# Graph attention on eight cores: the heads' vectors as pairs of rows, graph 0 centred only and scaled behind its products, and new orders on all engines

## The chip, the cores and the metric

The kernel runs on the 8 cores of one Trainium2 chip. Each core takes 4 of the 32 graphs and all weights, and no core waits for another. The metric is the device time of the slowest core in microseconds, as the median of several runs.

## The reference, cut to what matters

```python
# x: [32, 256, 256], adj: [256, 256]; per core 4 graphs
h = relu(layernorm(x))
def gat(x, W, a, slope):                      # per head
    Wh = x @ W
    e = leaky(Wh @ a[:O] [:, None] + Wh @ a[O:] [None, :], slope)
    return softmax(where(adj > 0, e, -1e9)) @ Wh
h = concat([elu(gat(h, W_heads[i], a_heads[i], 0.01)) for i in range(4)])   # 4 heads of 256
o = elu(gat(h, W_out, a_out, 0.01))
y = relu(o @ w1 + b1) @ w2 + b2 + o
x = x + layernorm(y) * gamma + beta
h = relu(layernorm(x))
x = x + concat([gat(h, W, a, 0.2), h @ W])    # W: [256, 128]
```

layernorm subtracts the mean and divides by sqrt(var + 1e-5) over the 256 features.

## The kernel before

A core's four graphs are g0 to g3; a graph is a tile of 128 partitions by two halves (m0, m1) of 128 nodes by 256 features. Every instruction belongs to a named step ("whole 0 1", "scores h2"), and five tables, TENSOR, SCALAR, VECTOR, GPSIMD and SYNC, say at which place of which engine's queue each step stands for each of the four graphs. `run` issues the steps in that order; each engine works strictly through its own list, and the steps wait for one another by counted semaphores (`Done`). PLACE gives each TensorE step its PSUM bank; a step also waits (`freed`) for the last reader of the bank's former use. So the orders are written out by hand in the tables, and nothing is reordered at run time.

A graph's steps are: `stats x`, `aggregate x`, `var_eps x` on VectorE, the power -1/2 of the variance on GpSimd (`rsqrt x`, L873), `norm_x` (L1389), the transposes `turn_x` (L1569), the copies that apply the ReLU, the products with the heads' weights, then per head `row` (L1491, the transposed row of scores), `scores` (L961), `mask_and_min` (L1262), `exps` (L968), `invert`, `scale`, `turn` (L1510), the product `attend`, and `elu_exps`, `clip`, `elus`; the merging layer (`merge`, `row merge`, ..., `attend merge`); `ffn_up`, `ffn_down`; `stats y`, `gamma_y` (L1368), `make_x1` (L1380), the second layer norm (`stats x1` ... `norm_x1`), `turn_x1` (L1668), `x1_keep`, the last layer (`last_values` L1679, `row last`, ..., `attend last` L1531), `last_result` (L1437), `second_half`, and the stores by SyncE (L832). In graph 3 the steps behind the merge are cut into halves m0 and m1, to shorten the end of the kernel.

Graphs 1 to 3 go through the heads in split precision: each operand is held as a high fp32r part and a low one, and `three` (L1466) issues three fp32r products. Graph 0 goes in whole f32: `whole i m` (L1580) multiplies half m with the raw weights of head pair i (24 products of 256 columns are ahead of `fcol`), and `fcol` (L1592) multiplies with the folded vectors.

The folded vectors are W a for each head and side: 16 VectorE reductions (`fold_heads`, L1139) of the raw weights with the attention vector, which must stand in all partitions. `spread_a` (L1474) puts it there: a product of a row of ones with the head's row of `a_rows`, K = 1, f32, 512 columns, into a bank. `a_rows` holds head h in partition 32h and is loaded from ScalarE's queue. SyncE's queue loads graph 0's x first, then the four heads' weights (256 KB each), the other graphs and the rest.

`keep_clock i` issues IDLE_PRODUCTS[i] products of ones with ones that nobody reads. Before: 5 at the start, 1 behind `turn_x m1`, 5 ahead of `attend last` of graph 2. In the trace an f32 product is two instructions.

Of the kernel before, what the change touches and what calls it, by code (L numbers as in the profile page):

```python
# [17 lines left out]
F32 = mybir.dt.float32  # L18
# [6 lines left out]
P = 128  # L25
# [4 lines left out]
IDLE_PRODUCTS = (5, 1, 5)  # L30
# [5 lines left out]
    "spread_a 2": (1,),  # L36
    "spread_a 1": (2,),
    "spread_a 0": (3,),
    "spread_a 3": (4,),
    "turn_x m1": (5, None, None, None),  # L40
    "keep_clock 1": (6,),
    "whole 0 1": (7,),
    "turn_x m0": (8, None, None, None),
    "whole 1 1": (9,),
    "whole 0 0": (10,),
    "fcol": (11, None, None, None),
    "row h2": (12, 41, 53, 71),
    "row h1": (13, 26, 46, 75),
    "row h3": (14, 27, 55, 74),
    "row h0": (15, 33, 48, 70),  # L50
    "turn_x": (None, 16, 24, 52),
    "whole 1 0": (17,),
    "values 2": (None, 18, 37, 60),
    "values 5": (None, 19, 39, 63),
    "values 3": (None, 20, 44, 57),
    "values 4": (None, 21, 40, 61),
    "values 1": (None, 22, 34, 62),
    "turn h2": (23, 54, 68, 84),
    "turn h3": (25, 43, 77, 90),
    "attend h2": (28, 59, 73, 94),  # L60
    "turn h1": (29, 38, 65, 91),
    "attend h3": (30, 47, 81, 97),
    "turn h0": (31, 49, 69, 82),
    "values 0": (None, 32, 42, 66),
    "attend h1": (35, 45, 72, 95),
    "attend h0": (36, 56, 79, 86),
    "merge 1": (50, 78, 88, 101),
    "merge 0": (51, 76, 87, 102),
    "row merge": (58, 85, 92, 104),
    "turn merge": (64, 89, 98, None),  # L70
    "attend merge": (67, 93, 100, None),
    "ffn_up": (80, 96, 103, None),
    "ffn_down": (83, 99, 106, None),
    "turn_x1": (105, 107, 122, None),
    "turn merge m0": (None, None, None, 108),
    "last_values 0": (109, 115, 125, 132),
    "last_values 1": (110, 114, 127, 133),
    "turn merge m1": (None, None, None, 111),
    "attend merge m0": (None, None, None, 112),
    "attend merge m1": (None, None, None, 113),  # L80
    "row last": (116, 118, 130, 134),
    "ffn_up m0": (None, None, None, 117),
    "ffn_up m1": (None, None, None, 119),
    "ffn_down m0": (None, None, None, 120),
    "ffn_down m1": (None, None, None, 121),
    "turn last": (123, 124, 135, None),
    "attend last": (126, 128, 137, None),
    "turn_x1 m0": (None, None, None, 129),
    "turn_x1 m1": (None, None, None, 131),
    "keep_clock 2": (136,),  # L90
    "turn last m1": (None, None, None, 138),
    "turn last m0": (None, None, None, 139),
    "attend last m1": (None, None, None, 140),
    "attend last m0": (None, None, None, 141),
}
# [1629 lines left out]
```

## Time and profile before

| | us |
|---|---|
| median of 3 runs | 141.55 |
| the runs | 140.79, 141.55, 141.92 |
| span of the profiled execution, slowest core (core 6) | 140.0 |
| spans of its eight cores | 137.8 (core 0) to 140.0 (core 6) |
| TensorE busy | 133.0 (95% of the span) |
| VectorE, ScalarE, GpSimd busy | 117.4, 108.6, 28.4 |
| most that the DMA queues moved in one fortieth of the span | 311 GB/s |

The profiled execution is known by its span, from a core's first to its last instruction. A run's time is that of the slowest core with what lies around its span; the runs lie 0.8 to 1.9 us above this span. Busy shares are averages over the whole span, over stages with different limits.

### The profile page before, as it was taken

The page shows a single profiled execution, that of the slowest core. Times are in us where ns is not written, and L with a number is a line of the kernel's source. Part 1 is how long each engine was busy: PE and PEld are TensorE (multiplying, and loading weights), DVE is VectorE, ACT ScalarE, POOL GpSimd, SP SyncE. Part 2 cuts the span into 40 slices and gives each one's busy share as a digit, 9 for nine tenths or more (in the row PEclk, how much of TensorE's full clock was granted, in tenths as well). Part 3 has the DMA queues.
Part 4 walks back from the last instruction along what each step waited for, and adds up shares of the span by engine and source line. Part 5 has one row for each costly group of instructions (what it writes and reads, how often), then busy time and mean ns, then how long its engine had stood idle before and what let it go on. Part 6 is the DMA issues. An engine that isn't in the chain of part 4 may idle for free.

```text
span 140.0 us, 3015 instructions; the slowest of 8 cores (137.8 to 140.0 us)
## 1 busy us (share of the span) xinstructions
PE 133.0 (95%) x914; PEld 122.6 (88%) x914; DVE 117.4 (84%) x432; ACT 108.6 (78%) x296; POOL 28.4 (20%) x39
## 2 busy tenths in 40 slices
PE   7699899999999999999999999999999999999682
PEld 6178889989999999998999989999989989978481
DVE  0698399999999989899999599797989759998862
ACT  4044399999999999998989899968944387994760
POOL 2345604030197100002000000005033101135000
PEclk9999999999999999999999999999999999999998
DMA  4999876100000000000000000000000000000114
GB/s 113 208 300 311 201 93 81 51 2 0 2 0 5 0 0 0 5 0 2 5 2 0 0 0 5 0 0 0 0 5 0 2 2 0 5 0 0 75 75 150
DMA packets 5062, 5.95 MB, mean 43 GB/s; under 512 B 948, under 2 KB 3380, under 8 KB 5048
## 3 DMA queue, kind: packets, MB, share of 16 engines
q1 hardware_dynamic: 5040, 5.77, 17.1%
q8 instruction: 7, 0.11, 0.4%
q14 instruction: 7, 0.06, 0.1%
q10 hardware_dynamic: 8, 0.01, 0.0%
HBM read 4.73 MB, written 1.05 MB: 41 GB/s over the span
## 4 chain that ended last, share of the span: by engine, by line
PE 87%; DVE 5%; DMA 3%; issue 2%; ACT 1%; POOL 0%; POOLq 0%; DVEq 0%; ACTq 0%
PE ps L1466 41%; PE ps L1510 7%; PE ps L1580 7%; PE ps L1635 5%; PE ps L1538 5%; PE ps L1550 5%; PE ps L1656 4%; PE ps L1491 4%; DMA x_in<-in_x 3%; PE ps L1569 2%; PE ps L1679 2%; PE ps L1531 1%; PE ps L1650 1%; PE ps L1668 1%; DVE stats_x L1238 1%
## 5 line engine op out<-in xcount | busy, mean ns | idle before, releaser
L1466 PE MATMUL ps<-Wo_lo,cat_hi 128*128 128x258 f32 x64 | 18.5, 290 | 0.0
L1466 PE MATMUL ps<-Wo_hi,cat_hi 128*128 128x258 f32 x64 | 18.1, 283 | 0.0
L1466 PE MATMUL ps<-Wo_hi,cat_lo 128*128 128x258 f32 x64 | 18.1, 282 | 0.0
L968 ACT ACTIVATE work<-work,row_min_h 128x256 f32<-128x256 f32 x32 | 16.4, 538 | 0.4 <-DVE row_min_h L1262 0.4
L1002 ACT ACTIVATE work<-ps 128x512 f32<-128x512 f32 (+1 forms) x21 | 12.2, 581 | 4.2 <-PE ps L1538 3.0
L1303 DVE SCALAR_TENSOR_TENSOR work<-work,ps 128x512 f32<-128x512 f32 (+1 forms) x21 | 13.6, 653 | 0.9 <-ACT work L1008 0.8
L1466 PE MATMUL ps<-probsT_lo,val_hi 128*128 128x256 f32 x48 | 14.3, 298 | 0.0
L1262 DVE CUSTOM_DVE_ANT_0 work<-work,mask_first 128x256 f32<-128x256 f32 x36 | 13.6, 418 | 0.3 <-ACT work L961 0.3
L961 ACT ACTIVATE work<-ps,fcol_heads 128x256 f32<-128x256 f32 x32 | 13.4, 495 | 0.5 <-PE ps L1491 0.5
L1466 PE MATMUL ps<-probsT_hi,val_lo 128*128 128x256 f32 x48 | 13.4, 279 | 0.0
L1466 PE MATMUL ps<-probsT_hi,val_hi 128*128 128x256 f32 x48 | 13.4, 279 | 0.0
L1466 PE MATMUL ps<-Wv_lo,hT_hi 128*128 128x344 f32 x36 | 12.3, 342 | 0.0
L1466 PEld LDWEIGHTS ps<-Wo_lo,cat_hi 128*128 128x128 f32 x64 | 12.1, 190 | 0.0
L1466 PEld LDWEIGHTS ps<-Wo_hi,cat_lo 128*128 128x128 f32 x64 | 12.1, 189 | 0.0
L873 POOL TENSOR_TENSOR rstd_x<-var_eps_x,half_neg 128x2 f32<-128x2 f32 (+1 forms) x10 | 6.7, 672 | 26.5 <-DVE var_eps_x L1253 26.5
L1466 PEld LDWEIGHTS ps<-Wo_hi,cat_hi 128*128 128x128 f32 x64 | 12.1, 189 | 0.0
L1510 PE MATMUL ps<-ident,work 128*128 128x128 f32 x80 | 11.8, 274 | 0.1
L1466 PE MATMUL ps<-Wv_hi,hT_hi 128*128 128x344 f32 x36 | 11.5, 320 | 0.0
L1466 PE MATMUL ps<-Wv_hi,hT_lo 128*128 128x344 f32 x36 | 11.5, 319 | 0.0
L873 POOL TENSOR_TENSOR rstd_y<-var_eps_y,half_neg 128x2 f32<-128x2 f32 (+1 forms) x5 | 3.2, 639 | 39.3 <-DVE var_eps_y L1253 39.3
L842 POOL TENSOR_TENSOR cat_lo<-work,cat_hi 128x512 fp32r<-128x512 f32 x4 | 5.2, 1311 | 25.7 <-ACT cat_hi L912 24.8
L1510 PEld LDWEIGHTS ps<-ident,work 128*128 128x128 f32 x80 | 9.3, 141 | 1.2 <-issue 0.3
(152 smaller groups left out, 398.5 us busy)
## 6 DMA issues: line engine op xcount, KB each, us to landing
x_in<-in_x SPq DMA_DIRECT2D x4, 256.0 KB, 6.8
work<-in_L_gnn_W_heads SPq DMA_DIRECT2D x4, 256.0 KB, 5.4
work<-in_L_gnn_W_out SPq DMA_DIRECT2D x3, 256.0 KB, 7.5
out<-x_in SPq DMA_DIRECT2D x3, 256.0 KB, 2.0
adj_sb<-in_adj SPq DMA_DIRECT2D x1, 256.0 KB, 7.3
y_centred<-in_L_gnn_W_out SPq DMA_DIRECT2D x1, 256.0 KB, 9.3
late<-in_L_gnn_a_out SPq DMA_DIRECT2D x1, 256.0 KB, 9.4
Wu<-in_L_gnn_w SPq DMA_DIRECT2D x1, 256.0 KB, 8.1
```

Source lines behind the costliest of these rows:

```text
L873: nc.gpsimd.tensor_tensor(rstd[n][:, g, at], var_eps[n][:, g, at], half_neg[:, at], ALU.pow).then_inc(ln_rstd.on["pool"], 1)
L961: nc.scalar.activation(probs_of(n, g)[:, m, :], src, ACT.Prelu, bias=col[:, m, u.head:u.head + 1], alpha=u.slope).then_inc(scored.on["act" ...
L968: nc.scalar.activation(probs_of(n, g)[:, m, :], probs_of(n, g)[:, m, :], ACT.Exp, scale=-1.0, bias=row_min[n][:, g, m:m + 1], accum_out=ro ...
L1002: nc.scalar.activation(elu_from(n)[:, :, nodes(m)], attended_in(n, g, m), ACT.Exp).then_inc(elu_exp.on["act"], 1)
L1262: nc.vector.tensor_tensor_reduce(probs_of(n, g)[:, m, :], probs_of(n, g)[:, m, :], mask[:, m, :], -1.0, 3e38, ALU.add, ALU.min, row_min[n] ...
L1303: nc.vector.scalar_tensor_tensor(out=part, in0=part, scalar=-1.0 if by_act else 1.0, in1=attended_in(n, g, m), op0=ALU.mult, op1=ALU.max). ...
L1466: ins = nc.tensor.matmul(out_ap, l, r, start=first and i == 0, stop=final and i == 2)
L1510: last = nc.tensor.transpose(to, probs_of(n, g)[:, at, j * P:(j + 1) * P], ident[:])
L1538: last = nc.tensor.matmul(to[:, k, :], merge_vals[g % 2][:, j, k * P:(k + 1) * P], probsT_one[n][g % 2][:, j, nodes(m)], start=j == 0, sto ...
L1550: last = nc.tensor.matmul(to[:, k, :], val_whole[:, j, c:c + P], probsT_whole(n)[:, j, :], start=j == 0, stop=j == M - 1)
L1580: last = nc.tensor.matmul(bank(f"whole {i} {m}", 0)[:, h * D:(h + 1) * D], hT_whole[:, k, m * P:(m + 1) * P], raw_pairs[i][:, h, k, :], st ...
L1635: last = nc.tensor.matmul(to[:, d, :], Wu[:, k, d * P:(d + 1) * P], elu_from("merge")[:, k, nodes(m)], start=k == 0 and d == 0, stop=k == ...
```

## The change

*Vectors.* `a_rows` is cleared first (VectorE), then loaded twice: head h in partition 32h from ScalarE's queue and in 32h + 1 from SyncE's, behind head 0's weights. A new step `high_a` on ScalarE rounds all of it to fp32r (`a_part`), and `split_a` on VectorE writes less_high * a_part + a_rows, with less_high -1 in partitions 32h and 0 elsewhere: the low part in the first row of the pair, the rounded vector in the second. `spread_a` multiplies two rows of ones with the pair, one fp32r product in place of one f32 product.

*Graph 0.* `centre_x` in place of `norm_x` subtracts the mean only, ahead of the ReLU and the products; the factor rstd is positive, so it passes the ReLU. It is applied in `whole_keep` (ScalarE and VectorE alike) and in `fcol_keep` (`fcol` before). `var_eps x` and `rsqrt x` stay.

*Orders.* All tables, PLACE and TURN_PLACE are new. At the start TensorE has `keep_clock 0` (7 products), `keep_clock 1` (3, once x has landed), `turn_x m1`, `keep_clock 2` (1), the four spreads, `turn_x m0`, then the `whole` steps; before, `turn_x m0` stood behind the first `whole`. The 5 products that stood ahead of `attend last g2` are now `keep_clock 3`, the last step of all. From GpSimd to VectorE go `w_lo 0 1`, `second_half g1`, `split_lo h0 g3`, `split_lo h2 g3`; from ScalarE to VectorE `scale merge m1 g3`, `add_b2 m1 g3`, `add_b2 g2` and several `scale`, `clip` and `split_hi` steps; the other way `clip merge m1 g3`, `turn_hi last m0 g3` and six more `clip` and `split_hi`. The stores keep their order (g0, g1, g2, g3's m1, g3's m0).

Near the end, in order, before and after:

```
VectorE before: second_half g0, add_b2 m0, mask last g0, norm_x1 g2, mask last g1, stats y m0, aggregate y m0,
  var_eps y m0, gamma_y m0, stats y m1, make_x1 m0, aggregate y m1, var_eps y m1, stats x1 m0, gamma_y m1,
  aggregate x1 m0, make_x1 m1, ..., norm_x1 m0, invert last g0, norm_x1 m1, last_result g0, x1_keep m1,
  mask last g2, second_half g2, invert last g1, last_result g1, second_half g3, mask last g3, inverts,
  last_result g2, turn_hi last m0, last_result m1, last_result m0
VectorE after: second_half g0, var_eps x1 g2, elus merge m1, add_b2 m1, add_b2 m0, mask last g0, norm_x1 g2,
  mask last g1, stats y m0, aggregate y m0, var_eps y m0, gamma_y m0, stats y m1, make_x1 m0, aggregate y m1,
  invert last g1, invert last g0, var_eps y m1, stats x1 m0, gamma_y m1, aggregate x1 m0, make_x1 m1, ...,
  norm_x1 m0, norm_x1 m1, mask last g2, x1_keep m1, second_half g1, g2, g3, mask last g3, invert last g2,
  last_result g1, last_result g0, inverts of g3, last_result g2, last_result m0, last_result m1
ScalarE before: ..., ffn_relu m1, exps last g0, exps last g1, x1_keep g2, ..., last_keep 0 g3, last_keep 1 g3,
  exps last g2, scores last g3, turn_hi last g2, exps last g3, turn_hi last m1
ScalarE after: ..., ffn_relu m1, exps last g0, x1_keep g2, exps last g1, ..., exps last g2, last_keep 0 g3,
  last_keep 1 g3, turn_hi last g2, scores last g3, exps last g3, turn_hi last m0, turn_hi last m1
```

The rest of the diff, cut:

```diff
-IDLE_PRODUCTS = (5, 1, 5)
+IDLE_PRODUCTS = (7, 3, 1, 5)
...
             for h in range(H):
+                if h == 1:
+                    sp.wait_ge(rows_cleared, 1)
+                    load(a_rows[1:P:P // H, :], a_heads, loaded_a)
...
             def whole_keep(i, m):
+                act.wait_ge(*ln_rstd.half("rsqrt x", 0, m))
                 act.wait_ge(*whole_made.whole(f"whole {i} {m}", 0))
-                hi_copy(val_whole[:, m, 2 * i * D:2 * (i + 1) * D], bank(f"whole {i} {m}", 0), whole_kept)
+                nc.scalar.activation(val_whole[:, m, 2 * i * D:2 * (i + 1) * D], bank(f"whole {i} {m}", 0), ACT.Identity,
+                                     scale=rstd["x"][:, 0, m:m + 1]).then_inc(whole_kept.on["act"], 1)
...
+            def high_a():
+                act.wait_ge(loaded_a, 32)
+                hi_copy(a_part[:], a_rows[:], a_high)
+            act.wait_ge(rows_cleared, 1)
             load(a_rows[0:P:P // H, :], a_heads, loaded_a)
...
+            def split_a():
+                dve.wait_ge(*a_high.whole("high_a", 0))
+                nc.vector.scalar_tensor_tensor(out=a_split[:], in0=a_part[:].bitcast(F32), scalar=less_high[:, 0:1], in1=a_rows[:],
+                                               op0=ALU.mult, op1=ALU.add).then_inc(a_divided.on["dve"], 1)
...
+            def centre_x(g, m):
+                dve.wait_ge(*ln_chain.whole(ln_name("aggregate", "x", m), g))
+                dve.nop(nofuse=True)
+                nc.vector.tensor_scalar(xn[g % 2][:, m, :], x_in[g][:, m, :], moments["x"][:, g, m, 0:1], None,
+                                        ALU.subtract).then_inc(xn_done.on["dve"], 1)
...
+            nc.vector.memset(a_rows[:], 0.0).then_inc(rows_cleared, 1)
+            nc.vector.memset(less_high[:], 0.0).then_inc(set_up_dve, 1)
...
             def keep_clock(i):
                 freed(pe, f"keep_clock {i}", 0)
+                if i == 1:
+                    pe.wait_ge(x_loaded[0], 16)
...
             def spread_a(h):
-                quarter = slice(P // H * h, P // H * h + 1)
+                pair = slice(P // H * h, P // H * h + 2)
                 freed(pe, f"spread_a {h}", 0)
-                pe.wait_ge(loaded_a, 16)
-                nc.tensor.matmul(bank(f"spread_a {h}", 0), ones[quarter, :], a_rows[quarter, :], start=True, stop=True
+                pe.wait_ge(*a_divided.whole("split_a", 0))
+                nc.tensor.matmul(bank(f"spread_a {h}", 0), ones[pair, :].bitcast(F32R), a_split[pair, :], start=True, stop=True
                                  ).then_inc(a_spread.on["pe"], 1)
```

## Rows read from the trace of the kernel before

**Rows 1.** Windows, core 6: busy us and instructions per engine, PEclk, DMA share, GB/s.
```profile
17.30:123.20 105.90, 105.90 (x768) 1.00 0.06 9
...
119.00:123.20 4.20, 4.20 (x36) 3.99 (x34) 4.14 (x20) 4.00 (x15) 0.69 (x1) 1.00 0.01 4
```

**Rows 2.** Chain that ended last, core 6: start us, us, what.
```profile
46.72 5.76 PE ps L1466 x48
...
123.26 0.44 DVE stats_y L1238
...
137.46 0.35 DVE x_in L1437
```

**Rows 3.** Timeline, core 6, TensorE: start us, us of the group, line, out<-in, count.
```profile
4.23 2.09 PE L1474 MATMUL ps<-a_rows,ones 1*128 1x512 f32 x8 [0.75 <-DMA a_rows<-in_L_gnn_a_heads]
6.85 0.67 PE L1569 MATMUL ps<-ident,xn 128*128 128x128 f32 x2 [0.53 <-DVE xn L1389]
...
8.04 3.75 PE L1580 MATMUL ps<-work,h1T 128*128 128x256 f32 x8
11.59 0.63 PE L1569 MATMUL ps<-ident,xn 128*128 128x128 f32 x2
12.01 4.08 PE L1580 MATMUL ps<-work,h1T 128*128 128x256 f32 x16
15.93 0.95 PE L1592 MATMUL ps<-fold,h1T 128*128 128x8 f32 x8
```

**Rows 4.** Timeline, core 0, TensorE.
```profile
6.92 3.12 PE L1580 MATMUL ps<-work,h1T 128*128 128x256 f32 x8
...
10.10 3.62 PE L1580 MATMUL ps<-work,h1T 128*128 128x256 f32 x16
13.56 0.95 PE L1592 MATMUL ps<-fold,h1T 128*128 128x8 f32 x8
```

**Rows 5.** Timeline, core 6, VectorE at the start.
```profile
4.57 0.43 DVE L1238 BATCH_NORM_STATS2 stats_x<-x_in 128x6 f32<-128x256 f32 x1 [4.57 <-DMA x_in<-in_x]
5.10 0.18 DVE L1246 BATCH_NORM_AGGREGATE moments_x<-stats_x 128x2 f32<-128x6 f32 x1
...
6.29 0.41 DVE L1389 TENSOR_SCALAR xn<-x_in,moments_x,rstd_x 128x256 f32<-128x256 f32 x1
...
12.41 0.75 DVE L1238 BATCH_NORM_STATS2 stats_x<-x_in 128x6 f32<-128x256 f32 x2
```

**Rows 6.** DMA issues, core 6, those from 1.12 to 1.2: KB, us to landing.
```profile
work<-in_L_gnn_W_heads SPq DMA_DIRECT2D x1, 256.0 KB, 3.7
```

**Rows 7.** Costs of 128x512: a page group (busy, mean ns), a timeline row.
```profile
L1303 DVE SCALAR_TENSOR_TENSOR work<-work,ps 128x512 f32<-128x512 f32 (+1 forms) x21 | 13.6, 653 | 0.9 <-ACT work L1008 0.8
...
7.84 1.14 ACT L912 ACTIVATE Wv_hi<-work 128x512 fp32r<-128x512 f32 x2
```

**Rows 8.** Timeline, core 6, the tail: VectorE, ScalarE, GpSimd.
```profile
124.59 0.53 ACT L968 ACTIVATE probs_last<-probs_last,row_min_last 128x256 f32<-128x256 f32 x1
...
124.77 0.69 POOL L888 TENSOR_TENSOR x_in<-last_vals,x_in 128x256 f32<-128x256 f32 x1
...
125.01 0.72 DVE L1380 SCALAR_TENSOR_TENSOR x_in<-val_whole,rstd_y,x_in 128x256 f32<-128x256 f32 x1
...
125.86 0.15 DVE L1253 TENSOR_SCALAR var_eps_y<-moments_y 128x1 f32<-128x1 f32 x1
...
126.87 0.48 DVE L1380 SCALAR_TENSOR_TENSOR x_in<-val_whole,rstd_y,x_in 128x256 f32<-128x256 f32 x1
```

**Rows 9.** Core 6, the end: TensorE's timeline; line 832 (ns to issue, us to land).
```profile
135.20 0.62 PE L1510 MATMUL ps<-ident,probs_last 128*128 128x128 f32 x4
...
136.24 1.13 PE L1531 MATMUL ps<-last_vals,probsT_last 128*128 128x128 f32 x8 [0.41 <-ACT probsT_last L912]
...
L832 SPq DMA_DIRECT2D out<-x_in x5: 332/344/360, 130.2 to 137.9; - x5
...
DMA to landing us min/median/max: 1.7/2.0/2.1
```

More of the change, by code:

```diff
@@ L156 @@
[L156 to L167 removed]
+    "w_hi 0 1": (6,),
@@ L288 @@
-    "invert last m0": (None, None, None, 241),
-    "invert last m1": (None, None, None, 243),
-    "turn_hi last m0": (None, None, None, 245),
-    "last_result m1": (None, None, None, 246),
-    "last_result m0": (None, None, None, 247),
+    "stats x m0": (1, None, None, None),
+    "aggregate x m1": (2, None, None, None),
+    "centre_x m1": (3, None, None, None),
+    "split_a": (4,),
+    "aggregate x m0": (5, None, None, None),
+    "var_eps x m0": (6, None, None, None),
+    "centre_x m0": (7, None, None, None),
@@ new lines @@
+    "aggregate y": (163, 191, 213, None),
+    "var_eps y": (164, 195, 214, None),
+    "gamma_y": (168, 196, 215, None),
+    "make_x1": (170, 198, 216, None),
+    "stats x1": (171, 201, 217, None),
+    "aggregate x1": (173, 202, 219, None),
+    "clip merge": (None, 175, 197, None),
+    "var_eps x1": (182, 205, 221, None),
+    "fold_last": (199,),
+    "norm_x1": (203, 206, 226, None),
+    "add_b2": (None, None, 204, None),
+    "invert merge m0": (None, None, None, 208),
+    "scale merge m0": (None, None, None, 209),
@@ new lines @@
+    "invert merge m1": (None, None, None, 211),
+    "scale merge m1": (None, None, None, 212),
+    "elus merge m0": (None, None, None, 218),
+    "second_half": (220, 250, 251, 252),
+    "elus merge m1": (None, None, None, 222),
+    "add_b2 m1": (None, None, None, 223),
+    "add_b2 m0": (None, None, None, 224),
+    "mask_and_min last": (225, 227, 248, 253),
+    "stats y m0": (None, None, None, 228),
+    "aggregate y m0": (None, None, None, 229),
+    "var_eps y m0": (None, None, None, 230),
@@ L293 @@
+    "aggregate x1 m1": (None, None, None, 244),
+    "var_eps x1 m1": (None, None, None, 245),
+    "norm_x1 m0": (None, None, None, 246),
+    "norm_x1 m1": (None, None, None, 247),
+    "x1_keep m1": (None, None, None, 249),
+    "last_result": (256, 255, 259, None),
+    "invert last m0": (None, None, None, 257),
+    "invert last m1": (None, None, None, 258),
+    "last_result m0": (None, None, None, 260),
+    "last_result m1": (None, None, None, 261),
 }
@@ L375 @@
[L375 to L387 removed]
+    "keep_clock 0": (1,),
@@ new lines @@
+    "keep_clock 1": (7,),
+    "turn_x m1": (6, None, None, None),
+    "keep_clock 2": (1,),
+    "spread_a 0": (3,),
+    "spread_a 3": (1,),
+    "spread_a 2": (0,),
+    "spread_a 1": (2,),
+    "turn_x m0": (4, None, None, None),
+    "whole 0 1": (7,),
+    "whole 1 1": (5,),
+    "whole 0 0": (4,),
+    "fcol": (6, None, None, None),
+    "row h2": (4, 3, 4, 1),
+    "row h1": (1, 1, 0, 1),
+    "row h3": (7, 2, 2, 7),
+    "row h0": (5, 2, 5, 2),
+    "turn_x": (None, 3, 2, 4),
+    "whole 1 0": (2,),
```

648 lines of the change are left out of this document (307 added, 341 removed).

## The prediction

> **What bounds the kernel now.** I read the windows of the slowest core first. From 17.3 to 123.2 us TensorE is busy 105.90 of 105.90 us [rows 1]: there its work alone sets the time, and the change gives it the same products to do. The chain of waits agrees: it is TensorE without a gap until 123.24, then VectorE with `stats y m0` of graph 3 and a ladder of short steps over all engines to the end [rows 2]. So only two stretches can move: the start, to `fcol`, and the tail, from 123.2.
>
> The start counts in full. Span less the start of `fcol` (L1592) is 140.0 - 15.93 = 124.1 us on core 6 and 137.8 - 13.56 = 124.2 us on core 0 [rows 3, 4]. The cores differ only in when `fcol` begins. Two things set that. One is W, the start of the first `whole`: 8.04 on core 6, 6.92 on core 0. The other is TensorE's clock: the granted-clock column reads 1.00 also here, but the spacing of the products shows the two levels. Eight products of L1580 last 3.75 us on core 6 (424 ns apart with the last one's tail, 1.2 GHz), sixteen last 3.62 us on core 0 (216 ns apart, 2.4 GHz) [rows 3, 4]. With L the moment of the rise, fcol = W + 24 x 0.216 + 0.2 (`turn_x m0`) + (L - W) / 2. Core 6's sixteen last 4.08 instead of 3.62, so some two of them are slow and L is about 13.0: 8.04 + 5.4 + 2.5 = 15.9, as the row has it. On core 0 the first eight take 3.12 instead of 3.75, three are fast, L is about 9.4: 6.92 + 5.4 + 1.25 = 13.6.
>
> **The start, part by part.** Core 6. *Centring only.* Before, `norm_x m1` runs from 6.29, behind stats, aggregate, var_eps, the second half's three steps, and a power on GpSimd [rows 5]. After: both stats (0.75 for a pair, from 4.57: to 5.3), aggregate 0.18 with a handover to 5.55, another handover of 0.1, centring 0.41: ready at 6.05, 0.65 earlier than 6.70. `turn_x m1` then starts at 6.2 instead of 6.85. The power stays, but its reader is now the copy behind the products, which before starts at 13.6: covered by 6 us. The scaled copies on ScalarE and VectorE are the same instructions with a factor: nothing.
>
> *Pairs of rows.* New: a clearing of 128 x 512 and small memsets on VectorE, idle until 4.57: hidden. The first load waits for the clearing and the second stands behind head 0, which is issued at 1.15 and lands 3.7 later, at 4.85 [rows 6]; SP's queue is held by one more issue, some 0.4 us, ahead of head 1, and head 1 is needed only at W: hidden. Then `high_a` on ScalarE, 0.57 (two in 1.14 [rows 7]), from 4.95 to 5.5; `split_a` on VectorE, of a size with L1303's 0.65 [rows 7], stands behind `centre_x m1`: 6.0 to 6.6. Everything behind it on VectorE waits: aggregate, var_eps, `centre_x m0` (0.2 + 0.2 + 0.4) end at 7.4, and `turn_x m0` can't start before 7.5. On core 0, where x lands 1.1 earlier and the vectors hardly do, this path binds.
>
> *The spread.* Before, four f32 products of 512 columns take 2.09 us together, while TensorE has nothing else [rows 3]. After, one fp32r pass each. At the fast level 48 fp32r products of 258 columns take 5.76 us, 0.12 each [rows 2], so 512 take 0.24, or 0.48 at the slow level. Bounds: 0.5 if the four overlap as before, 1.9 if they follow one another. A single f32 product of 512 columns is worth two of L1580's pairs, 1.7 us at 424 ns, and four took 2.09: they overlapped, each on its own rows. I take 0.5.
>
> TensorE's order after is `turn_x m1` (6.2, 0.47), one idle product (two instructions of 128 columns like the two of `turn_x m0`, 0.42, to 7.1), spread (to 7.6), `turn_x m0` (0.42, as from 11.59 to 12.01 [rows 3]), first `whole` at W = 8.0. So W hardly moves; the gain is that `turn_x m0` is no longer between the products: fcol = 8.0 + 5.2 + (L - 8.0) / 2. With L still 13.0 that is 15.7, 0.25 earlier. If L moves with the beginning of dense work (6.85 to 6.2: L 12.35) it is 15.4, 0.55 earlier; if the short spread, with two rows of weights, counts as a pause and L moves with its end (7.6: L 13.75), it is 16.1, 0.15 later. I take the middle of the first two, **-0.4**. VectorE's sixteen folds move from 6.62..12.41 to about 7.5..13.1, before TensorE's 15.6: hidden. On core 0, whose `fcol` begins at 13.56, that cover is thin; it is not the core that sets the time.
>
> **The middle.** New orders, and `w_lo 0 1` goes from GpSimd to VectorE (about 0.65). VectorE's steps stand one behind another there, so some wait may open; none can close, since TensorE has no idle time [rows 1]. From 0 to +0.5; I take **0**, since each product I followed from 18 to 30 us had its operands within 0.1 us.
>
> **The tail, from 123.2.** (a) VectorE ahead of `stats y m0`: `scale merge m1` (0.35) and `add_b2 m1` (two parts of 128 columns, 0.4) come to it, `clip m1` (0.3) leaves, and it was busy nearly without a gap: 0 to +0.5, I take +0.2. (b) `second_half g1` leaves GpSimd, where it runs 124.77 to 125.46 beside `make_x1 m0`, which lasts 0.72 where its twin lasts 0.48 [rows 8]: -0.24. (c) `invert last g1` and `g0` now stand ahead of `var_eps y m1` on VectorE, and behind them seven steps of the chain. They need `exps last g1`, which ScalarE now runs after `exps last g0` and `x1_keep g2`: from 124.75 at the earliest, two of 0.53 [rows 8], to 125.85, later by what ScalarE is late. VectorE comes there at 125.6. With two inversions (0.15, one shadowed) `var_eps y m1` moves from 125.86 to about 126.15: +0.3, bounds +0.15 (no wait) and +1.0 (ScalarE 0.5 behind). (d) At the end the half m0 of graph 3 goes first and its transposes start before the second exponential ends. Now both halves' transposes (135.20), copies and products (136.24, 1.13) stand between, and the last `last_result` starts at 137.46 [rows 2, 9]. After, only the second half's transposes (0.4), copy (0.4) and products (0.6) do: -0.6. But SP's order is still m1, then m0, so the last store waits for another issue, 0.34 [rows 9]: -0.25 net. (e) The five products of `keep_clock` before `attend last g2` move behind everything, beside the last store, which takes 1.7 to land [rows 9]: at most -0.1, and I take 0. (f) `last_result g0` and `g1` go behind `mask_and_min last g3`, so three stores of 256 KB and two halves leave in one burst from 135.3: 1.05 MB at the 311 GB/s of the start's fastest slice need 3.4 us. Their first bytes move at 136.2 at the latest, so at that rate they are through by 139.6, where the last would land by 139.5 by itself: +0.1, bounds 0 and +0.5. Sum +0.2 - 0.24 + 0.3 - 0.25 + 0.1 = **+0.1**, bounds -0.5 and +1.6.
>
> Sum: -0.4 + 0 + 0.1 = -0.3 on the profiled span of 140.0, which is 0.8 to 1.9 us below the three runs (140.79 to 141.92). What lies around the span, and the drawing of the slowest core, I carry over: 141.55 - 0.3 = **141.2 us**. A measurement here tells about 1%, 1.4 us, from no change.
>
> **Rivals.** *The clock rises earlier* (0.20). Idle products now run to 3.95, and three more from x's landing, 4.57 to 5.85, then a gap of 0.35 to `turn_x m1`. Before, the gap was 6.32 to 6.85 and 2 us of one-row products preceded it. If this counts as unbroken work from 4.6, L is 4.6 + 6.15 = 10.75, fcol 8.0 + 5.2 + 1.4 = 14.6: -1.3 at the start, 140.3 us in all. For it: nearly all of TensorE's time from 4.6 on is then filled. Against: the pause of 0.35 remains, and on core 6 the one-row products and the product in a row before 8.04 did not bring the rise before 13.0.
> The Trainium skill (TensorE: Matmul & The Clock Gate, What's actually happening) says that the slow clock is the default and activity releases it; by that rule this rival is the outcome, 140.3 us. The trace agrees in that each core read begins slow and rises once.
>
> *VectorE's queue behind one exponential* (0.13), the slower side: (c) at its upper bound and (a) at +0.4, since ScalarE carries `x1_keep g1` and `clip m1` into the same stretch. Then the tail is +0.4 - 0.24 + 1.0 - 0.25 + 0.1 = +1.0; with a start at -0.1 the time is 142.4. It decides once `exps last g1` ends after 126.3. For it: VectorE is in order, and ScalarE is busy 4.00 and VectorE 4.14 of 4.20 us from 119.0 to 123.2 [rows 1]. Against: an exponential pair moved by one step is all that the order asks.
>
> *No gain at the start* (0.22): W is set by `split_a` and the spread instead of by the power, and L moves with the spread's end. Start +0.15, tail +0.1: 141.8. For it: W is 8.0 against 8.04 by my own count. The pairs of rows would then do what they say (a short spread) where nobody waited.
>
> My forecast has 0.45. The range leaves out a fifth at the ends: 139.9 to 142.3. Faster by over 1% (below 140.1) needs the clock rival nearly whole, with some of the forecast's lower edge: 0.19. Slower by over 1% (above 143.0): the queue rival with a bare wait in the middle, 0.10. Within 1%: 0.71.
>
> **What would show it.** In the trace after: `centre_x m1` begins 1.0 us after x lands, against 1.7 for `norm_x m1`; four fp32r spreads in about 0.5 us; the first `whole` within 0.2 of 3.45 us after x lands; TensorE again without idle time from `row` to `ffn_down m0`, and span less fcol's start at 124.0 to 124.5; `var_eps y m1` waiting for `exps last g1`; the two last stores 0.35 apart. The prediction is wrong if span less fcol leaves 123.5 to 125, if L comes less than 5 us after x lands on all cores, or if the four spreads take over 1 us.

## The result, and the profile after

The kernel after: 157.7 us as the median of 6 runs (158.09, 157.65, 157.76, 142.99, 157.92, 144.62), the kernel before 141.37 beside it. In four of the six, two or four cores hold a granted clock of 0.81 from about 12 us to the end; such a run is called disturbed here, and it stays in the median, since how often it comes turned out to depend on the kernel. The other two runs give a ratio of 1.0177 to the kernel before (1.0132 to 1.0221). In a second set of 6, on another occasion, one run of six was disturbed, the median was 142.60 and the ratio 1.0086 (1.0059 to 1.0113). So the kernel is slower also where nothing is disturbed, by 0.9 to 1.8%. Predicted was 141.2 us, with 142.3 as upper end.

The cores of the profiled execution (157.65 us), span and mean clock:

```profile
core 0: 140.6 us, clock 0.988
core 1: 140.2 us, clock 0.988
core 2: 138.7 us, clock 0.999
core 3: 140.9 us, clock 0.988
core 4: 155.9 us, clock 0.827
...
core 7: 155.9 us, clock 0.827
```

There are three kinds of core: one at 1.00, three at 0.988, four at 0.827 (means over the span). The windows (us of the window, busy us and count per engine, PEclk) of a core of each kind show when its clock is short:

```profile
core 0: us, PE busy (x) PEld busy (x) DVE busy (x) ACT busy (x) POOL busy (x), PEclk, DMA share, GB/s
...
8.00:12.00 4.00, 4.00 (x13) 3.26 (x13) 4.00 (x25) 2.40 (x5) 4.00 (x5) 0.59 1.00 296
12.00:16.00 4.00, 3.85 (x23) 3.40 (x21) 2.28 (x14) 1.96 (x3) 1.29 (x2) 1.00 1.00 198
...
core 2: us, PE busy (x) PEld busy (x) DVE busy (x) ACT busy (x) POOL busy (x), PEclk, DMA share, GB/s
...
8.00:12.00 4.00, 4.00 (x20) 3.56 (x21) 4.00 (x25) 2.54 (x6) 3.97 (x5) 1.00 1.03 341
...
15.00:121.00 106.00, 105.92 (x772) 101.46 (x772) 101.61 (x361) 87.18 (x243) 15.67 (x18) 1.00 0.07 14
...
core 4: us, PE busy (x) PEld busy (x) DVE busy (x) ACT busy (x) POOL busy (x), PEclk, DMA share, GB/s
...
12.00:16.00 4.00, 3.57 (x22) 3.20 (x21) 3.54 (x20) 2.23 (x4) 1.62 (x2) 0.83 0.98 188
16.00:20.00 4.00, 4.00 (x23) 3.67 (x22) 3.97 (x18) 4.00 (x13) 0.93 (x1) 0.81 0.90 222
20.00:123.00 103.00, 103.00 (x653) 98.86 (x653) 88.63 (x299) 74.71 (x200) 13.11 (x15) 0.81 0.04 7
```

Core 0 falls back to the low level once, between 8 and 12 us, and does 13 matmuls there where core 2 does 20. Core 4 works at 1.00 until about 12 us, then at 0.81 to the end: 653 matmuls in 103 us. Neither was in the trace of before, whose clock rose once, late, and stayed up until the last products. The middle is as it was: TensorE busy 105.92 of 106.0 us on core 2, against 105.90 of 105.90 [rows 1].

Core 2's timeline answers to [rows 3, 4, 5] and, at its end, to [rows 8, 9]:

```profile
0.98 4.65 PE L1510 MATMUL ps<-ones 128*128 128x128 f32 x20 [0.98 <-POOL ones L908]
5.56 0.48 PE L1619 MATMUL ps<-ident,xn 128*128 128x128 f32 x2
5.88 0.39 PE L1510 MATMUL ps<-ones 128*128 128x128 f32 x2
7.19 0.51 PE L1524 MATMUL ps<-a_split,ones 2*128 2x512 f32 x4 [0.93 <-DVE a_split L1171]
7.84 0.48 PE L1619 MATMUL ps<-ident,xn 128*128 128x128 f32 x2
8.15 5.35 PE L1630 MATMUL ps<-work,h1T 128*128 128x256 f32 x24
13.42 1.03 PE L1642 MATMUL ps<-fold,h1T 128*128 128x8 f32 x8
...
5.07 0.35 DVE L1419 TENSOR_SCALAR xn<-x_in,moments_x 128x256 f32<-128x256 f32 x1
6.38 0.75 DVE L1171 SCALAR_TENSOR_TENSOR a_split<-a_part,less_high,a_rows 128x512 fp32r<-128x512 f32 x1 [0.96 <-ACT a_part L923]
...
5.72 0.63 ACT L923 ACTIVATE a_part<-a_rows 128x512 fp32r<-128x512 f32 x1 [1.66 <-DMA a_rows<-in_L_gnn_a_heads]
...
133.48 0.85 DVE L1475 SCALAR_TENSOR_TENSOR x_in<-ps,row_rec_last,x_in 128x128 f32<-128x128 f32 x2 [0.48 <-issue]
...
134.39 1.38 PE L1510 MATMUL ps<-ones 128*128 128x128 f32 x10 [0.50 <-DVE x_in L1475]
```

The clock is up at 5.56: `turn_x m1` takes 0.48 where it took 0.67 [rows 3]. The pair's second load, issued at 1.63 behind two loads of 256 KB, landed at 5.70, 4.07 later; TensorE, its clock already up, waits 0.93 us for `split_a` ahead of the spreads. `fcol` begins at 13.42, earlier than on any core before (13.56 to 15.93). Yet span less `fcol` is 125.3, not 124.1. The last result ends at 134.33, the span at 138.7: 4.4 us, against 2.2 before. The DMA view of 132 to 139 us, in 40 slices, shows what lies there:

```profile
GB/s 0 0 0 0 0 0 0 140 421 339 433 340 398 374 374 375 363 363 456 305 328 316 316 258 12 12 12 23 23 18 23 23 23 18 0 0 0 0 0 0
...
q8 instruction: 1, 0.02, 0.8%
...
out<-x_in SPq DMA_DIRECT2D x2, 128.0 KB, 2.8
```

At 136.2 us nearly all of the stores is through; then a trickle of 12 to 23 GB/s lasts 1.7 us more, in a stretch where queue q8 has loaded one piece of instructions. The halves' stores land in 2.8 us, against 1.7 [rows 9]. That piece is one more than before. The profile's pages of before and after, in this order (pieces, MB, share of 16 engines):

```profile
q8 instruction: 7, 0.11, 0.4%
...
q8 instruction: 8, 0.13, 0.3%
```

### The profile page after: what moved, and what is told of

The parts are those of the page before. It is cut to its first block, busy times and chain, and to the rows that moved or that the text cites. A ratio compares the mean times of both kernels' runs of the same rounds, so it can differ in the third digit from the quotient of the medians.

```text
span 155.9 us, 3052 instructions; the slowest of 8 cores (138.7 to 155.9 us)
## 1 busy us (share of the span) xinstructions
PE 149.6 (96%) x920; PEld 140.2 (90%) x920; DVE 124.3 (80%) x457; ACT 105.9 (68%) x283; POOL 24.2 (16%) x35
## 4 chain that ended last, share of the span: by engine, by line
PE 90%; DMA 3%; DVE 2%; ACT 1%; issue 1%; SPq 1%; DVEq 0%; ACTq 0%
PE ps L1516 41%; PE ps L1560 8%; PE ps L1588 5%; PE ps L1685 5%; PE ps L1706 5%; PE ps L1600 5%; PE ps L1630 5%; PE ps L1541 4%; PE ps L1729 3%; PE ps L1581 3%; DMA a_rows<-in_L_gnn_a_heads 3%; PE ps L1700 1%; PE ps L1619 1%; PE ps L1510 1%; PE ps L1718 1%
## 5 line engine op out<-in xcount | busy, mean ns | idle before, releaser
L1516 PE MATMUL ps<-Wo_lo,cat_hi 128*128 128x258 f32 x64 | 20.2, 316 | 0.0
L1516 PE MATMUL ps<-Wo_hi,cat_hi 128*128 128x258 f32 x64 | 19.5, 304 | 0.0
L1516 PE MATMUL ps<-probsT_lo,val_hi 128*128 128x256 f32 x48 | 15.5, 323 | 0.0
L1516 PE MATMUL ps<-probsT_hi,val_hi 128*128 128x256 f32 x48 | 14.6, 305 | 0.0
L1516 PE MATMUL ps<-probsT_hi,val_lo 128*128 128x256 f32 x48 | 14.6, 305 | 0.0
L1334 DVE SCALAR_TENSOR_TENSOR work<-work,ps 128x512 f32<-128x512 f32 (+1 forms) x21 | 13.7, 654 | 0.5 <-ACT work L1021 0.3
L1516 PEld LDWEIGHTS ps<-Wo_hi,cat_lo 128*128 128x128 f32 x64 | 14.0, 219 | 0.1
L1516 PEld LDWEIGHTS ps<-Wo_lo,cat_hi 128*128 128x128 f32 x64 | 14.0, 219 | 0.1
L1516 PEld LDWEIGHTS ps<-Wo_hi,cat_hi 128*128 128x128 f32 x64 | 14.0, 219 | 0.0
L1516 PE MATMUL ps<-Wv_lo,hT_hi 128*128 128x344 f32 x36 | 13.9, 385 | 0.0
L1560 PE MATMUL ps<-ident,work 128*128 128x128 f32 x80 | 13.6, 305 | 0.0
L1560 PEld LDWEIGHTS ps<-ident,work 128*128 128x128 f32 x80 | 11.0, 156 | 0.7
L1128 DVE TENSOR_TENSOR probsT_lo<-ps,probsT_hi 128x512 fp32r<-128x512 f32 x12 | 8.2, 685 | 3.1 <-ACT probsT_hi L923 3.0
L923 ACT ACTIVATE merge_vals<-ps 128x258 f32<-128x258 f32 x8 | 3.0, 391 | 11.2 <-PE ps L1516 11.2
```

The source lines that it names most:

```text
L1128: nc.vector.tensor_tensor(lo, src, hi.bitcast(F32), ALU.subtract).then_inc(finished, 1)
L1334: nc.vector.scalar_tensor_tensor(out=part, in0=part, scalar=-1.0 if by_act else 1.0, in1=attended_in(n, g, m), op0=ALU.mult, op1=ALU.max). ...
L1516: ins = nc.tensor.matmul(out_ap, l, r, start=first and i == 0, stop=final and i == 2)
L1560: last = nc.tensor.transpose(to, probs_of(n, g)[:, at, j * P:(j + 1) * P], ident[:])
```

## The experiments

18 experiments ran; e16 repeats the kernel after, e17 repeats e2. "Late rise" means that the clock rises in the first `whole` products or later, as before; "early", that it has risen ahead of them. Fallen: cores at a mean clock of 0.95 to 0.988, of all cores and runs, those at 0.81 included (the fallen of e12 are another thing: in its profiled execution the core of the lowest clock has its first `whole` products at full speed and the low level in its last microseconds). q8: pieces of instructions that this queue loaded. `fcol` and span less `fcol` are means over the profiled execution's cores with a clock of 0.99 or more.

| run | idle products | rise | disturbed runs | fallen | q8 | fcol | span - fcol | median us |
|---|---|---|---|---|---|---|---|---|
| before | 5,1,5 | late | 3 of 136 | 0 of 1040 | 7 | 14.5 | 124.16 | 141.2 |
| e4 old start, new orders | 5,1,5 | late | 0 of 12 | 0 of 96 | 7 | 14.5 | 123.75 | 140.85 |
| e1 after, fewer idle | 5,0,1,5 | late | 0 of 9 | 0 of 72 | 7 | 15.1 | 123.89 | 141.87 |
| e7 same, pair first | 5,0,1,5 | late | 0 of 12 | 0 of 96 | 7 | 14.7 | 123.83 | 141.25 |
| e10, e11 old start, new end | 5,1,5; 5,1,0 | late | 0 of 18 | 0 of 144 | 7 | 14.6, 14.4 | 123.69, 123.21 | 141.16, 140.50 |
| e5, e9 before, with nops | 5,1,5 | late | 0 of 24 | 0 of 192 | 7 | 14.6, 14.7 | 124.23, 124.20 | 141.37, 141.44 |
| e14 before, narrow products | 5 and 10 narrow,1,5 | late | 0 of 6 | 4 of 48 | 8 | 18.1 | 124.89 | 145.70 |
| after, e16 the same | 7,3,1,5 | early | 5 of 12 | 40 of 96 | 8 | 13.2 | 125.36 | 157.7, 142.60 |
| e6 after, none at the end | 7,3,1,0 | early | 9 of 14 | 42 of 112 | 7 | 13.0 | 123.81 | 156.10 |
| e2, e17 after, pair first | 7,3,1,5 | early | 22 of 28 | 24 of 224 | 8 | 12.4 | 125.40 | 156.82, 156.99 |
| e15 same, stage broken | 7,3,1,5 | early | 0 of 12 | 9 of 96 | 8 | 12.7 | 125.38 | 141.20 |
| e18 same, new end | 7,3,1,0 | early | 3 of 6 | 2 of 48 | 7 | 12.7 | 123.19 | 146.74 |
| e3, e12 old start, more idle | 12,1,5; 12,1,0 | early | 1 of 25 | 12 of 200 | 8 | 13.7, 13.4 | 124.96, 125.54 | 141.57, 141.65 |
| e13 same, ten idle | 10,0,0 | either | 0 of 12 | 11 of 96 | 7 | 14.1 | 123.28 | 141.52 |
| e8 as e3, stage unbroken | 12,1,5 | early | 0 of 6 | 25 of 48 | 8 | 14.0 | 125.05 | 142.97 |

### First four: where do the slow clocks come from?

e1_fewer_idle:

```diff
-IDLE_PRODUCTS = (7, 3, 1, 5)
+IDLE_PRODUCTS = (5, 0, 1, 5)
```

> The kernel after, with 5 idle products at the start in place of 7 and none behind x's landing in place of 3. It computes the same. In the kernel after TensorE's clock rises at 5 to 7.5 us, 4 of 6 runs then hold a die or a pair of cores at a granted clock of 0.81 from about 14 us to the end (157.7 us), and the other two (143.0, 144.6) have cores at 0.97 to 0.99. Theory 1 (the early rise is what the limiter answers): the rise comes at 9 us or later, as before, no run stands above 146 us, all cores show a mean clock of 1.00, and the time is 141.0 to 142.5. Theory 2 (TensorE's wait ahead of the spreads after an early rise brings it): the same here, since the rise comes behind that wait. Theory 3 (the new orders behind fcol bring it): still more than half of the runs above 150 us. Theory 4 (chance of these six runs): as the kernel before, none or one run of five above 146.

141.87 us, 1.0046 (1.0029 to 1.0064), none of 9 runs disturbed, no core below 0.999. Five idle products fewer at the start made the difference: they put the rise back into the `whole` products.

e2_pair_first, `if h == 1:` ahead of the pair's load becomes `if h == 0:`:

> The kernel after, with the vectors' second load issued ahead of head 0's weights in place of behind them. It computes the same. The load then lands at about 4.6 us in place of 5.7, the wait of 0.5 to 1.6 us ahead of the four spreads goes or halves, and the first product with head weights starts at 7.5 in place of 8.2 us. Theory 2 (the wait after the early rise brings the lower clock): no core below 1.00, no run above 146, and 139.5 to 141 us. Theory 1 (the early rise itself): most runs still at 150 to 158 us, and in the others cores at 0.97 to 0.99. Theory 3 (orders): as theory 1.

The wait goes (spreads at 6.0 to 6.4 us on seven cores), and 10 of 14 runs are disturbed, at 156.7 to 157.1. So the wait isn't what brings the 0.81. It may have to do with the fallen cores: of the cores not at 0.81, 14 of 66 fell here, against 23 of 38 in the first runs of after. The one fallen core of the profiled execution is the one whose spreads came last, at 7.09.

e3_before_idle, the kernel before with IDLE_PRODUCTS = (12, 1, 5):

> The kernel before with 12 idle products at the start in place of 5, so that TensorE works from 1.0 to about 5.6 us and the clock rises at about 5 us. Nothing else differs from the kernel before. Theory 1: the kernel before then shows what the kernel after shows: more than half of the runs at 150 to 158 us with a die or a pair of cores at 0.81, and cores at 0.97 to 0.99 in the rest. Theory 2: little of it, since behind the spreads there is hardly a wait: 139 to 140.5 us, since fcol starts 1 to 3 us earlier. Theory 3 and chance: no disturbed run, 139 to 140.5 us.

One run in 13 disturbed (158.32, die 1), the rest at 140.7 to 141.9. `fcol` came 0.8 us earlier, and nothing of it reached the time: 1.0018. Span less `fcol` is 124.3 to 124.4 on four cores and 125.4 to 125.9 on four.

e4_orders_only, the kernel before with all tables and banks of after behind `fcol`:

> The kernel before as far as fcol (its norm, its f32 spreads of one row, its idle products), with the kernel after's orders, banks and division of the engines behind fcol, to the end. It computes the same. Theories 1 and 2: no core below 1.00 and no run above 146 us; span less the start of fcol is 125.3 in place of 124.1 (the tail of the new orders), so 142.3 to 143.0. Theory 3: more than half of the runs at 150 to 158 us. By my prediction's own sum, the tail would be +0.1, 141.6.

140.85 us, 0.9981 (0.9963 to 0.9999): the orders are a small gain. All eight cores have 123.5 to 124.0. This refutes my expectation of 125.3 as "the tail of the new orders".

An early rise makes the 0.81 far more frequent in the kernel after. It isn't necessary: the kernel before, with its late rise, has it in 3 of 136 runs, and the eight experiments with a late rise in none of 81. It isn't sufficient either, as e3 shows. Over all runs with an early rise, those with the start of the kernel after are disturbed in 39 of 72 and those with the start of the kernel before in 1 of 43 (e3, e8, e12, and e13, where not every core rose early). So it takes something of the new start as well, and which part of it was not isolated.

### The loss at the end

What e3, e2 and after share, and e1 and e4 lack, is an eighth piece on q8. In e3 the same program shows both outcomes. On cores 0, 2, 3 and 7 the eighth piece comes 1.0 to 1.7 us behind the end of the span, and span less `fcol` is 124.3 to 124.4; on the other four it lies among the last stores, and it is 125.4 to 125.9. The view of 134 to 141 us, core 0 (span 137.3) and then core 1 (span 139.7); core 0's lone 94 at 138.2 is the piece:

```profile
GB/s 0 246 374 374 374 129 0 0 47 328 322 164 357 264 18 0 0 0 0 0 0 0 0 0 94 0 0 0 0 0 0 0 0 0 0 0 0 0 0 0
out<-x_in SPq DMA_DIRECT2D x2, 128.0 KB, 1.8
...
GB/s 0 0 0 0 0 0 0 0 12 269 480 363 316 59 0 0 123 322 246 35 12 12 29 252 363 147 29 23 0 0 0 0 0 0 0 0 0 0 0 0
out<-x_in SPq DMA_DIRECT2D x2, 128.0 KB, 2.7
```

e5_nops put 28 instructions `pe.nop(nofuse=True)` ahead of the first idle product of the kernel before, e9_more_nops 100:

> The kernel before with 28 instructions that do nothing ahead of TensorE's first idle product, where TensorE waits anyway; everything else is as before. In the traces so far, all cores whose queue q8 of instruction loads has 8 entries (the kernel after, its twin with the pair's load first, the kernel before with 12 idle products) end 1.3 to 1.5 us later behind the last result than those with 7. Theory F (TensorE's program has grown past a load of instructions, and the last piece is fetched at the end, beside or behind the stores): q8 has 8 entries, the 8th lands in the last 15 us, and span less the start of fcol goes from 124.1 to 125.3, the time to 142.3 to 142.8. Rival (it was the idle work of those kernels, or the stores, and the load is a bystander): the time stays at 141.2.

> The kernel before with 100 instructions that do nothing ahead of TensorE's first idle product. With 28 of them queue q8 still had 7 entries and the time did not move (141.37), so that test did not reach what it was to test. Theory F: now q8 has 8 entries, and last result to end grows from 2.2 by 1.3 us or so; the nops themselves may move the first idle products by 1 to 4 us, so the time is read by span less the start of fcol: 125.4 in place of 124.1. Rival (the entry is a bystander): 8 entries and 124.1. If q8 stays at 7, the queue doesn't count TensorE's instructions.

Both inconclusive: 141.37 and 141.44 us, 7 pieces, and no record in the trace shows that TensorE got the nops. So they did not reach what they were to test. e6_no_last_idle, the kernel after with IDLE_PRODUCTS = (7, 3, 1, 0):

> The kernel after without the 5 idle products that are its last step (11 in all, as in the kernel before). Theory F: q8 has 7 entries, the span of undisturbed cores (clock 1.00) falls from 138.7 to about 137.4, last result to end from 4.36 to 2.9 us, and undisturbed runs are at 140 to 141.5. Rival (five stores in one burst cost it all): last result to end stays at 4 us or more. The early rise of the clock is kept, so theory 1 of the first experiments expects most runs at 150 to 157 us.

The undisturbed cores have spans of 136.4 to 137.0 and 123.7 to 123.9 of span less `fcol`: 1.5 us less. q8 has 7 pieces. In the DMA view of core 2, 130 to 137 us, the trickle is gone although five stores leave in one burst as before:

```profile
GB/s 0 0 0 0 0 0 0 0 0 0 0 0 0 0 0 0 70 351 374 386 386 363 374 386 375 375 386 374 375 316 340 357 322 82 0 0 0 0 0 0
...
out<-x_in SPq DMA_DIRECT2D x2, 128.0 KB, 2.2
```

9 of 14 runs are disturbed; the undisturbed ones, 140.5 to 141.9, are set by fallen cores (42 of 112). That the 5 products at the end were not themselves the cost is told by e1, which has them and 123.9. e14_narrow_products lengthens TensorE's program by products without work, in the kernel before:

```diff
+                for _ in range(10 if i == 0 else 0):
+                    nc.tensor.matmul(spare[:, 0:1], ones[:], ones[:, 0:1], start=True, stop=True)
```

> The kernel before with 10 more f32 products at the start, of one column each, behind the 5 idle ones, in time that TensorE waits anyway. They add as many instructions as 10 idle products and hardly any work. Theory F: q8 has 8 entries, the last two stores land in 2.5 us or more in place of 1.7, span less the start of fcol is 125.2 in place of 124.1 and the time 142.2 to 142.7. If the piece of instructions hits a moment without stores, 124.1 and 141.3 with 8 entries. If it is the idle work and not the length: 7 entries and 141.3.

8 pieces, as expected. 20 instructions of one column took 4.26 us, 213 ns each, nearly as long as 128 columns, so they were no free work: `fcol` moved to 17.2 to 18.7 and the time to 145.7. One of its 6 runs, at 148.63, has the four cores of a die at 0.954 to 0.961. Span less `fcol` is 124.2 to 124.3 on three cores, up to 125.9 on the others. Core 4 (124.3) has its last stores landing in 1.9 us; on core 0 (125.3) they land in 3.0, and its DMA view of 136 to 144 us shows how long q8's piece took there:

```profile
q8 instruction: 1, 0.02, 1.3%
...
out<-x_in SPq DMA_DIRECT2D x2, 128.0 KB, 3.0
```

1.3% of 16 engines over 8 us is 1.7 us on one engine, for 16 KB (my working: 0.013 x 16 x 8). On core 4 the same view has 0.8%, 1.0 us, and nothing was late. So an eighth piece among the stores costs from nothing to 1.7 us; behind the end it costs nothing. A likely reason is that it costs where it shares an engine with a last store. That is inferred from the trickle and not shown: packets aren't shown by engine in these views.

e12_idle_early and e13_ten_idle have a repaired end and differ in the number of idle products, 13 and 10:

> The same as the kernel with the swapped stores, with 12 idle products at the start in place of 5 (13 in all). In the third experiment this brought the early rise: fcol at 13.0 to 14.3 us in place of 13.8 to 15.2, with all of its gain lost to 1.3 us at the end if theory F holds. Here TensorE's program is 4 products longer than the shortest, and shorter by 3 than the third experiment's. Theory F: q8 has 7 entries, 139.0 to 139.6 us, with about one run in ten at 150 or more. If early starts are lost to something else than the instruction load: 140.2 to 140.6.

> The kernel with early results, swapped stores and 12, 1 and 0 idle products had an early rise (fcol 12.9 to 14.2), 8 entries of q8, the last two stores landing in 2.8 in place of 1.9 us, and 141.65 us; with 5, 1 and 0 it had fcol at 13.7 to 15.0, 7 entries and 140.50. Here the idle products are 10, 0 and 0. Theory F (an eighth piece of TensorE's program, 16 KB on one DMA engine, lies in front of the last store's packets): 10 products are under the threshold, q8 has 7 entries, the stores land in 1.9, and the early rise is kept: 139.3 to 139.9 us. Rival (early starts are lost at the end for another reason): 141 or more with 7 entries.

e12 missed: 141.65 in place of 139.0 to 139.6, because 13 idle products already bring the eighth piece (stores landing in 2.9 on core 0). e13 has 7 and span less `fcol` 123.28, 2.3 less. But ten products end too near the rise. Its timelines of cores 4 and 0:

```profile
0.98 4.14 PE L1460 MATMUL ps<-ones 128*128 128x128 f32 x20 [0.98 <-POOL ones L897]
5.05 1.14 PE L1474 MATMUL ps<-a_rows,ones 1*128 1x512 f32 x8
...
12.61 0.95 PE L1592 MATMUL ps<-fold,h1T 128*128 128x8 f32 x8
...
0.98 4.63 PE L1460 MATMUL ps<-ones 128*128 128x128 f32 x20 [0.98 <-POOL ones L897]
5.54 2.09 PE L1474 MATMUL ps<-a_rows,ones 1*128 1x512 f32 x8
...
16.67 0.51 PE L1592 MATMUL ps<-fold,h1T 128*128 128x8 f32 x4
```

Core 4's last idle products are fast already, core 0's never are, nor its first eight `whole` products (3.78 us): 135.9 against 139.7 us of span in one execution. In one run of 12, at 139.15 us, every core had the early rise, to judge by the spans (136.2 to 137.3). The slowest of eight decides, so the median is 141.52.

### The pair of rows and the stores

e7_fewer_idle_pair_first is e1 with the pair's load ahead of head 0:

> The kernel after with 5, 0, 1 and 5 idle products and with the vectors' second load ahead of head 0's weights. Against the first experiment (late rise, pair behind head 0: 141.87 us, first product with head weights at 7.2 to 9.05 us, fcol at 14.2 to 16.6), this takes the pair's wait away: spreads at about 6.0 in place of 6.9, first such product at 7.2, fcol 0.3 to 0.6 earlier if the clock rises when it did, 1.0 if the clock moves along. All cores at 1.00 and 140.9 to 141.5 us. If the pair's wait was hidden anyway, 141.9.

141.25, 0.62 below e1 (141.87, on another chip; the kernel before had 141.2 beside both): the wait for the pair's load costs that much, with a late rise. Even so e7 is not below e4, which has the old start.

e10_early_results is e4 with `last_result` g1 and g0 ahead of `second_half g2`; e11_store_order adds this, and IDLE_PRODUCTS = (5, 1, 0):

```diff
-    "store m1": (None, None, None, 3),
-    "store m0": (None, None, None, 4),
+    "store m0": (None, None, None, 3),
+    "store m1": (None, None, None, 4),
```

> The fourth experiment's kernel (start of before, orders of after, 140.85 us) with last_result g1 and g0 of VectorE moved ahead of second_half g2, so that the stores of graphs 0 and 1 leave some 4 us before the last ones. If the five stores in one burst cost what term (f) of my prediction had at +0.1 with a bound of 0.5: 140.3 to 140.75, last result to end 2.2 to 2.4 us. If they cost nothing: 140.85.

> The kernel with the early results, and SyncE stores graph 3's m0 ahead of its m1, as VectorE now makes them, and no idle products at the end (6 in all). The last store is then issued right behind the last result instead of one issue later (0.34): 0.2 to 0.35 below the kernel with the early results, 140.0 to 140.4.

e10: 141.16, span less `fcol` 123.69 against 123.75. The burst costs nothing that shows. e11: 140.50, 0.9940 (0.9919 to 0.9961), span less `fcol` 0.48 less. Its two edits, the order and the products left out at the end, were not separated.

### What beside the early rise brings 0.81?

e8_idle_unbroken is e3 with `turn_x m0` ahead of the first `whole`; e15_turn_between is e2 with it behind; e16_after_again, e17_pair_first_again repeat; e18_together is e15 with the end of e11.

> The kernel before with 12 idle products at the start, as in the third experiment (early rise, 1 run of 13 disturbed), and with turn_x m0 ahead of the first whole product, so that the 24 products of graph 0 with the raw head weights stand unbroken, as in the kernel after. If it is the unbroken f32 stage at the full clock that the limiter answers, more than a third of the runs stand at 150 us or more. If it is the coincidence of the cores' starts (first such product between 6.8 and 7.3 us on seven cores in the twin with the pair first, 7.5 to 8.8 in the third experiment), again about one in ten.

> The kernel after with the pair's load first, as in the second experiment (10 of 14 runs at 156 to 157 us), and with turn_x m0 behind the first whole product in place of ahead of it, so that the f32 stage is broken as in the kernel before. If the unbroken stage at full clock brings the 0.81, at most 2 runs of 14 stand above 150. If not, again half or more.

> The kernel after, unchanged, beside the others on one chip. If what it showed was of its first chip: no run above 146. If it is the kernel's: half or more of the runs at 156 to 158 us, always in pairs of cores (0 and 1, 2 and 3, 4 and 5, 6 and 7), and 142.5 to 144.6 in the rest.

> The kernel of the second experiment, unchanged: the kernel after with the pair's load first, its 24 f32 products with raw weights unbroken. Beside a kernel in which they are broken. If the unbroken stage at full clock brings the 0.81: a third or more of the runs at 155 to 157 us. If the earlier 10 of 14 was the job's chip: at most 1.

> All that the runs pointed to, in one kernel: the kernel after, the pair's load first, turn_x m0 behind the first whole product, no idle products at the end (11 in all), last_result g1 and g0 ahead of second_half g2, and m0 stored ahead of m1. fcol at 11.9 to 13.4 as in the kernel with the turn between, q8 with 7 entries (-1.4), the end of the swapped stores (-0.5): span less the start of fcol 123.2, spans 135.1 to 136.7, and 1.5 more on a core whose clock falls back once: 138.5 to 139.9 us. At most one run above 150, if the broken stage keeps the 0.81 away; half of them, if nothing but chance did.

e8: 142.97, none of 6 disturbed, 25 of 48 cores fallen. e15: 141.20, none of 12 disturbed. That looked like an answer: the 24 f32 products in one piece at full clock. But e16 beside it had only 1 of 6, and in the last pair e17 had 12 of 14 and e18, stage broken, 3 of 6. So the broken stage does not keep the 0.81 away. Whether it makes it rarer stays open: 3 of 18 against 22 of 28, but on one occasion 0 of 12 beside 1 of 6 (e15, e16), on another 3 of 6 beside 12 of 14 (e18, e17), and e18 has a new end too.

e18's undisturbed runs are at 138.23, 138.39 and 138.58 us: 0.9793 (0.9765 to 0.9820), the best of all kernels here. Its undisturbed profiled execution:

```profile
core 0: 136.5 us, clock 1.000
core 1: 135.4 us, clock 0.999
...
core 5: 136.7 us, clock 1.000
```

The other three are at 154.9 to 155.7, so as a median it loses. The best version without disturbed runs is e11: its six runs are at 140.23 to 140.70, where the kernel before has a median of 141.27 beside it.

What the counts do show: the 0.81 takes pairs of cores. Of 63 pairs (0 and 1, 2 and 3, 4 and 5, 6 and 7) with a core under 0.9, none had its other core above; and often one pair of a die had it and the other didn't. The Trainium skill (TensorE: Matmul & The Clock Gate, Seeing it yourself) describes a peak-current limiter that takes the whole die to 13/16 of the clock once a third core of it starts dense matmuls. The level agrees, 0.81. The rest does not: here it takes pairs, and all eight cores of the kernel before run dense matmuls for 105 us without it in 133 of 136 runs. What sets it off here stays open.

## Why the prediction was wrong

**The rival "the clock rises earlier" is what happened, but its price had the wrong sign.** It forecast L = 10.75 and 140.3 us. The clock was up at 5.6, 1.5 us after x landed, so this L was 5 us late too (a rise less than 5 us behind x on all cores was one of the signs of being wrong): the prediction left a gap between the idle products (3.95 to 4.57), and on every core of the profiled execution they ran on unbroken, 20 instructions from 0.98 us. With no slow product and no `turn_x m0` between, fcol = W + 24 x 0.216 held: 8.15 + 5.2 = 13.35 against 13.42. The cores that keep their clock have `fcol` 1.3 us earlier in the mean (13.2 against 14.5). The failed step is that L was treated as an event without consequences, after which the clock stays: nothing in the trace of before could price a clock that falls again, and the prediction gave it no bound. A fallen core pays about 1.6 us (e16: `fcol` less W is 6.86 on a fallen core, 5.27 on a whole one), and with 40 of 96 fallen the slowest core is nearly always one. A disturbed run pays some 15 us (157.7 against 142.60), and why it comes stays open.

**Term (e), `keep_clock` moved to the end, was set to 0 and costs 1.5.** The prediction counted what the products do and not how many instructions TensorE has: 16 idle products in place of 11. Taking out five gives the 1.5 back, at the end (e6, 123.81) or at the start (e1, 123.89). That there are 7 pieces on q8, and that a later one could meet the stores, was in the trace of before and not read. It is the reason that span less `fcol` left the bounds set for it (123.5 to 125), at 125.3.

**The pair's load was late.** The prediction let it land at 4.85, with head 0; it landed at 5.70. `split_a` ended at 7.13 in place of 6.6, the first `whole` stood 4.0 us behind x's landing in place of 3.45, and W was 8.15 in place of 8.0. With a late rise the whole start costs: e1 less e4 is +1.0 us, where -0.4 was forecast. The rival "no gain at the start" gave 141.8 and e1 measured 141.87, but this is luck: the rival has +0.15 at the start and +0.1 in the tail, the runs +1.0 (e1 less e4) and -0.4 (e4).

**What held.** Centring began 0.95 us after x landed (1.0 forecast); the four spreads took 0.51 (0.5); the middle moved by nothing; the burst, term (f), cost nothing that e10 could show (+0.1 forecast, at 311 GB/s; the view of 132 to 139 us has 305 to 456 GB/s while the burst lasts). The rival "VectorE's queue behind one exponential" didn't occur: both inversions ran at 123.17 without a wait. Of the tail, the orders gave -0.4 (e4) where (a) to (d) and (f) sum to +0.1.

**Sum for the kernel after, e16.** Whole cores: `fcol` 13.1 + 125.4 = 138.5. The slowest of the profiled execution is fallen and has `fcol` at 15.5: + 125.7 = 141.2, and this run's time is 142.94 (median 142.60). Without the eighth piece and without falls the same kernel would stand near 139, as an estimate: e6 shows its whole cores at 136.4 to 137.0, and in e16 1.7 us lie around the span.

## What to carry to other kernels

Treat an early clock as a change of state to be measured over many runs: read the clock of every core in every run, not one profile's mean. Shortening the wait behind the rise left fewer cores to fall, but disturbed runs came no less often. Count instructions as well as work: a handful of idle products can add a piece to an engine's program, and its load may land among the last stores. And where eight cores run, ask how likely it is that all of them get a gain, since one fallen core takes it away.

## What the runs showed that was not expected

- A clock that has risen falls back for a stretch within the first products. In e17 it was the core with the longest wait ahead of the spreads: core 3 waited 1.16 us (spreads at 6.99) and fell, core 1 waited 0.29 (6.06) and didn't:

```profile
6.99 0.51 PE L1524 MATMUL ps<-a_split,ones 2*128 2x512 f32 x4 [1.16 <-DVE a_split L1171]
...
7.99 7.01 PE L1630 MATMUL ps<-work,h1T 128*128 128x256 f32 x24
...
6.06 0.51 PE L1524 MATMUL ps<-a_split,ones 2*128 2x512 f32 x4 [0.29 <-DVE a_split L1171]
...
7.03 5.34 PE L1630 MATMUL ps<-work,h1T 128*128 128x256 f32 x24
```

  In the kernel after core 2 waited 0.93 and kept its clock, and core 0 waited 0.52 and fell, so that wait alone doesn't decide.
- The granted clock of 0.81, held from about 12 us to the end, on pairs of cores, in 5 of 12 runs of the kernel after and 22 of 28 of the one with the pair first, and in none of 21 of the two with five idle products fewer.
- An f32 product of one column costs TensorE 213 ns an instruction at the low level, nearly as much as one of 128 columns (229, from ten in e14: 0.98 to 3.27).
